# A one-core transformer tower on Trainium2: q and k in shared strips, paired low-tail products, expert biases off TensorE

## The chip, the cores and the metric

The kernel runs on one core of one Trainium2 chip. The metric is the device time of one execution in microseconds (us); lower is better. The profile comes from one further execution. Engines: PE is TensorE (matmuls), PEld its weight load, DVE is VectorE, ACT is ScalarE, POOL is GpSimd, SP issues most DMAs.

## The reference, cut to what matters

128 sequences of 128 tokens, width 192. An embedding, an attention block, and a block with attention, a dense MLP and four experts of which each token uses two.

```python
emb = jnp.take(WT, input_seq, axis=0)                       # token 0 gives zeros
# attention, 12 heads of 16
qkv = x @ w_qkv + b_qkv
scores = jnp.einsum('bhqd,bhkd->bhqk', q * scale, k)
out = jnp.einsum('bhqk,bhkd->bhqd', jax.nn.softmax(scores), v)
...
x = x + ctx @ out_w.T + out_b
x = x + jax.nn.gelu(x @ mlp_w1 + mlp_b1, approximate=False) @ mlp_w2 + mlp_b2
xm = _ln(x, ln2_g, ln2_b)
topv, topi = jax.lax.top_k(xm @ gate_w.T + gate_b, 2)       # comb: softmax over the two, else 0
for e in range(4):
    he = jax.nn.gelu(xm @ exp_w1[e] + exp_b1[e], approximate=False)
    oe = he @ exp_w2[e] + exp_b2[e]
    moe_out = moe_out + comb[..., e:e + 1] * oe
...
h = h + _L0_attn_ref(_layernorm(h), ...)
h = h + _L0_ffn_ref(_layernorm(h), ...)
```

## The kernel before

**Tiling.** Four sequences make a group: 512 token columns. There are 32 groups. All weights stay in SBUF. A projection from width 192 is done in f32r as a sum of high and low parts: the 128 head rows of the input are split into xa0/fa0 (high) and xa1/fa1 (low), and the 64 tail rows into xa2/fa2 (high, held twice, in rows 0:64 and 64:128) and xa3/fa3 (low, rows 0:64, the rest zero). The weights are split likewise; the tile `tail` holds the high part of the 64 tail rows in rows 0:64 and the low part in rows 64:128. `weights_first` (L815 to L819) makes one 128x512 output out of five products of 512 columns; `tokens_first` (L824 to L828) makes a 128x192 output out of five of 192 columns. The fifth product of each multiplies by the tile whose lower half is zero.

**Attention of a group** has two layers L. Per layer: statistics and normalising (DVE, with the reciprocal root on POOL), `turn` (eight PE transposes into PSUM, then ACT makes high parts and DVE low parts), `qk` (six outputs of 128x512: a head takes a strip of 32 rows, of which 16 are used, and q and k have three outputs each), `v`, five `peak` steps (scores of a sequence, 12 products in four row strips at L880, their maximum at L656 on DVE, transposed back at L891 and added to q), five `prob` steps (scores again at L905, exp on ACT, product with v at L917), `ctx` (transpose at L923, divided on DVE), `back` and `out`. The last step `hand` turns the result for the feed-forward part.

**Feed-forward of a group** has five blocks b, the MLP and four experts. `up` (b, m) is one `weights_first` into one of two PSUM banks U, followed by a gelu on ACT (L512). `down` (b, t) sums six products of `hid` and w2 (L969) in the one bank DB, and DVE adds it to the result xf. For an expert a product of `ones` and `eb2` (L965) puts the expert's bias into DB first, and DVE (L722) scales all by the token's share `comb`. `gate`, `rank` and `share` make `comb`.

**Order.** The program first runs the attention of group 0 alone, then 31 times the attention of one group merged with the feed-forward part of the group before (one outside, 30 in a loop), and last the feed-forward part of group 31 alone. Within the merge, a hand-written string ORDER says for every step whether attention (A) or feed-forward (F) comes next, and all engines follow the same string. Each engine runs its own instructions strictly in that order and waits on semaphores. SP loads the ids of the next group once the gather of this one has landed, and stores xf when the last `down` is added.

## Time and profile before

| | us |
|---|---|
| three runs, median (lowest to highest) | 4779.26 (4778.47 to 4786.93) |
| the profiled execution, its own time | 4785.65 |
| its span, first to last instruction | 4783.9 |
| attention of group 0 alone (from 72.0 to 210.9) | 138.9 |
| 31 merged groups (from 210.9 to 4684.8) | 4473.9 |
| feed-forward of group 31 alone | 99.1 |

PE is busy for 94% of the span, PEld 80%, DVE 46%, ACT 40%, POOL 11%. The three engines besides PE are never near full over a group. PE is read as follows: the length of a matmul in the timeline includes its way through the array, so two matmuls in a row overlap in the timeline, and what one costs is the distance from its start to the next one's start.

### The profile page before, as it was taken

Reading aid. Unit: us, or ns where it says so; the run is one execution under the profiler, and the core shown is the slowest. Engines: PE = TensorE matmul, PEld = TensorE weight load, DVE = VectorE, ACT = ScalarE, POOL = GpSimd, SP = SyncE. Lnnn points to the kernel's source line nnn. Section 1 sums busy time; section 2 is a strip of 40 time slices with the busy share of each in tenths; the row PEclk is TensorE's granted clock in tenths of the full one; section 3 lists DMA queues with packets and bytes.
Section 4 is the critical chain, followed back from the end, with each engine's and each line's share of the span. In section 5 each row is a group of like instructions: output and inputs, shape, how many; then the busy total and the mean of one; then the engine's idle time right before and its main releaser. Section 6 shows DMA issues by size and latency. Waiting matters only on the chain.

```text
span 4783.9 us, 100196 instructions
## 1 busy us (share of the span) xinstructions
PE 4503.7 (94%) x39744; PEld 3841.2 (80%) x39744; DVE 2182.4 (46%) x4908; ACT 1903.2 (40%) x2330; POOL 529.0 (11%) x536
## 2 busy tenths in 40 slices
PE   5799999999999999999999999999999999999998
PEld 4588888888888888888888888888888888878887
DVE  4444444444444444444444444444444444444441
ACT  0244343444443444443443443443443443433442
POOL 1101101101101011101011101011101011011000
PEclk8799999999999999999999999999999999999999
DMA  3000000000000000000000000000000000000000
GB/s 86 4 8 5 8 5 8 8 8 4 8 5 8 8 6 6 7 6 8 8 5 7 5 8 8 8 5 7 5 8 8 8 5 7 5 8 8 8 1 7
DMA packets 41083, 41.33 MB, mean 9 GB/s; under 512 B 12914, under 2 KB 36850, under 8 KB 40692
## 3 DMA queue, kind: packets, MB, share of 16 engines
q1 hardware_dynamic: 34548, 22.43, 1.7%
q0 software_dynamic: 6144, 12.59, 1.0%
q8 instruction: 379, 6.21, 0.5%
q14 instruction: 12, 0.10, 0.0%
HBM read 22.42 MB, written 12.58 MB: 7 GB/s over the span
## 4 chain that ended last, share of the span: by engine, by line
PE 77%; DVE 9%; issue 7%; ACT 3%; POOL 2%; DVEq 0%; SPq 0%; ACTq 0%; DMA 0%; POOLq 0%
PE db L969 18%; PE u L815 5%; PE att L880 5%; PE att L905 5%; PE ob L917 4%; PE u L818 4%; PE u L819 4%; PE u L817 4%; PE u L816 4%; DVE top L656 2%; PE att L815 2%; PE ob L923 2%; PE att L817 2%; PE att L818 2%; PE att L816 2%
## 5 line engine op out<-in xcount | busy, mean ns | idle before, releaser
L969 PE MATMUL db<-w,hid 128*128 128x192 f32 x7680 | 1370.7, 328 | 35.6 <-DVE xf L715 35.6
L512 ACT ACTIVATE hid<-u,b 128x512 f32<-128x512 f32 x960 | 657.6, 688 | 1607.7 <-PE u L819 1605.9
L969 PEld LDWEIGHTS db<-w,hid 128*128 128x128 f32 x7680 | 1235.1, 190 | 62.2 <-DVE xf L715 54.8
L656 DVE TENSOR_REDUCE top<-att 128x12 f32<-128x1536 f32 x256 | 450.3, 1759 | 306.9 <-PE att L880 306.9
L815 PE MATMUL u<-fa,w_hi 128*128 128x512 f32 x960 | 453.3, 472 | 60.0 <-issue 40.6
L484 ACT ACTIVATE prob<-att 128x1536 f32<-128x1536 f32 x256 | 371.7, 1452 | 236.7 <-PE att L905 235.7
L722 DVE SCALAR_TENSOR_TENSOR xf<-db,comb,xf 128x192 f32<-128x192 f32 x512 | 212.8, 416 | 546.8 <-PE db L969 546.8
L412 POOL TENSOR_SCALAR a_ve<-a_mv 128x4 f32<-128x4 f32 x96 | 22.0, 229 | 3413.7 <-DVE a_mv L589 3413.7
L819 PE MATMUL u<-fa,w_tail 128*128 128x512 f32 x960 | 391.4, 408 | 0.0
L818 PE MATMUL u<-fa,w_tail 128*128 128x512 f32 x960 | 391.3, 408 | 0.0
L817 PE MATMUL u<-fa,w_lo 128*128 128x512 f32 x960 | 391.1, 407 | 0.0
L816 PE MATMUL u<-fa,w_hi 128*128 128x512 f32 x960 | 389.6, 406 | 0.0
L880 PEld LDWEIGHTS att<-k,q 32*128 32x128 f32 x6144 | 202.3, 192 | 106.9 <-issue 76.1
L815 PEld LDWEIGHTS u<-fa,w_hi 128*128 128x128 f32 x960 | 187.7, 196 | 124.1 <-issue 86.1
L670 DVE COPY raw<-ob 128x384 f32<-128x384 f32 x256 | 142.7, 558 | 312.1 <-PE ob L917 312.1
L905 PE MATMUL att<-q,k 32*128 32x128 f32 x6144 | 248.2, 291 | 23.2 <-ACT prob L484 23.2
L880 PE MATMUL att<-k,q 32*128 32x128 f32 x6144 | 251.8, 294 | 16.9 <-DVE top L656 15.5
L905 PEld LDWEIGHTS att<-q,k 32*128 32x128 f32 x6144 | 198.7, 189 | 72.9 <-issue 39.9
L917 PE MATMUL ob<-prob,val 128*32 128x128 f32 x6144 | 224.1, 279 | 1.6 <-DVE nx L680 1.6
L819 PEld LDWEIGHTS u<-fa,w_tail 128*128 128x128 f32 x960 | 188.6, 196 | 45.2
L817 PEld LDWEIGHTS u<-fa,w_lo 128*128 128x128 f32 x960 | 188.1, 196 | 45.2
L818 PEld LDWEIGHTS u<-fa,w_tail 128*128 128x128 f32 x960 | 188.3, 196 | 43.9
(181 smaller groups left out, 6983.9 us busy)
## 6 DMA issues: line engine op xcount, KB each, us to landing
out<-xf SPq DMA_DIRECT2D x128, 96.0 KB, 1.6
w<-in_exp_w SPq DMA_DIRECT2D x4, 576.0 KB, 10.2
emb<-in_table,idx POOLq DMA_INDIRECT x128, 2.6
hid<-in_exp_w SPq DMA_DIRECT2D x4, 384.0 KB, 4.7
hid<-in_exp_w SPq DMA_DIRECT2D x8, 192.0 KB, 4.2
hid<-in_qk_w SPq DMA_DIRECT2D x2, 384.0 KB, 4.6
hid<-in_qk_w SPq DMA_DIRECT2D x4, 192.0 KB, 5.0
w<-in_mlp_w SPq DMA_DIRECT2D x1, 576.0 KB, 7.6
```

The source lines that it names most:

```text
L484: act.activation(prob[:, i % 2, :, :], A[:, :, 0:CW], ACT.Exp, scale=SCALE).then_inc(exp_done, 1)
L512: act.activation(hid[:, b % 2, i, :], U[u % 2][:, :], ACT.Gelu, bias=b1[:, b, i:i + 1]).then_inc(gelu_done, 1)
L656: dve.tensor_reduce(top[:, i % 2, :, :].rearrange("p c (j r) -> p j c r", j=J)[:, :, :, D], A[:, :, 0:CW].rearrange("p j (c n) -> p j c n" ...
L815: pe.matmul(dst, w.hi[:, cols], x[0][:, :], start=True, stop=False)
L816: pe.matmul(dst, w.hi[:, cols], x[1][:, :], start=False, stop=False)
L817: pe.matmul(dst, w.lo[:, cols], x[0][:, :], start=False, stop=False)
L818: pe.matmul(dst, w.tail[:, cols], x[2][:, :], start=False, stop=False)
L819: return pe.matmul(dst, w.tail[:, cols], x[3][:, :], start=False, stop=True)
L880: mm = pe.matmul(A[:, j, c * P:(c + 1) * P], q[rows, c, tok], k[rows, c, tok], start=True, stop=True)
L905: mm = pe.matmul(A[:, j, c * P:(c + 1) * P], k[rows, c, tok], q[rows, c, tok], start=True, stop=True)
L917: mm = pe.matmul(OB[SR * j:SR * (j + 1), c * P:(c + 1) * P], val[:, i - 1, J * c + j, :], prob[:, (i - 1) % 2, j, c * P:(c + 1) * P], star ...
L969: mm = pe.matmul(dst, hid[:, b % 2, m, tok], w2[b][:, m, :], start=(b == 0 and m == 0), stop=(m == MH - 1))
```

## The change

It has six parts.

1. **q and k share strips.** `strips` on the host interleaves q and k of a head in one strip of 32 rows (16 of q, 16 of k), so that a layer has three `qk` outputs in place of six (QK is C = 3). ACT reads each output twice: once times `front` (1 for the q rows, 0 for the k rows) plus a bias into q, once times `back` into `kback`; DVE then moves the k rows to the q rows with a shuffle within 32 partitions into k.
2. **Paired last products.** The fifth product has now 64 rows instead of 128: xa3/fa3 hold the low tail twice, and the tail weights lie for even output chunks in rows 0:64 and for odd ones in rows 64:128. `low_tail` of an even chunk and of the next, odd chunk stand behind each other, in the two halves of the array's rows and in two PSUM banks. So an even `up` starts the next one's bank, and it waits for both banks' gelus.
3. **Expert biases on POOL.** The `ones` by `eb2` products at L965 are gone. POOL forms the sum of comb times bias in `eb` (steps `sum`, seven operations of 768 columns), and adds it in `total` (four of 192 columns) after the last `down` of each sequence; SP's store waits for that.
4. **Heads first, finer waits.** The transposes of the heads come ahead of the tails', ACT writes the tails twice into a wider SBUF row (`twice`, EW = 256 columns) so that one transpose of 128 columns yields both copies, and PE waits for each high or low part just ahead of the product that reads it.
5. **`hand` turns into attention's banks** (A[:, 0] and A[:, 1]), the feed-forward `turn` into U[1] and DB.
6. **A new ORDER**, with the eight new steps.

The diff, cut to its core:

```diff
+                elif step == "sum":
+                    mine = eb2[:, i, :].unsqueeze(1).to_broadcast([P, T, E])
+                    share = comb[:, :, i:i + 1].to_broadcast([P, T, E])
+                    if i == 0:
+                        pool.wait_ge(comb_ready, count(comb_ready, g, 1))
+                        if any_yet(final, g, 0):
+                            pool.wait_ge(final, count(final, g, 0))
+                        pool.tensor_tensor(out=eb[:, :, :], in0=mine, in1=share, op=ALU.mult).then_inc(bias_sum, 1)
+                    else:
+                        if i == 1:
+                            pool.wait_ge(f_tr, count(f_tr, g, 4))
+                        pool.wait_ge(bias_sum, count(bias_sum, g, i))
+                        part = n3[:, :, 0:E]
+                        pool.tensor_tensor(out=part, in0=mine, in1=share, op=ALU.mult).then_inc(bias_part, 1)
+                        pool.wait_ge(bias_part, count(bias_part, g, i))
+                        pool.tensor_tensor(out=eb[:, :, :], in0=eb[:, :, :], in1=part, op=ALU.add).then_inc(bias_sum, 1)
+                elif step == "total":
+                    if i == 0:
+                        pool.wait_ge(bias_sum, count(bias_sum, g, NEXP))
+                    pool.wait_ge(dn_out, count(dn_out, g, DN - T + i + 1))
+                    pool.tensor_tensor(out=xf[:, i, :], in0=xf[:, i, :], in1=eb[:, i, :], op=ALU.add).then_inc(final, 1)
...
+                if step == "turn" or step == "back":
+                    n = 2 * L + (0 if step == "turn" else 1)
+                    if step == "turn":
+                        act.wait_ge(nx_ready, count(nx_ready, g, L + 1))
+                    else:
+                        act.wait_ge(ctx_out, count(ctx_out, g, T * (L + 1)))
+                    twice(nx).then_inc(nx_twice, 1)
+                    act.wait_ge(att_tr, count(att_tr, g, 2 * n + 1))
+                    if step == "back":
+                        act.wait_ge(v_done, count(v_done, g, 2 * L + 2))
+                    elif any_yet(op_done, g, 2 * L):
                         act.wait_ge(op_done, count(op_done, g, 2 * L))
-                    act.activation(xa[2][0:EB, :], A[0:EB, 1, :], ACT.Copy).then_inc(att_hi, 1)
-                    act.activation(xa[2][EB:P, :], A[0:EB, 1, :], ACT.Copy).then_inc(att_hi, 1)
-                    act.wait_ge(att_tr, count(att_tr, g, 4 * L + 2))
                     act.activation(xa[0][:, :], A[:, 0, :], ACT.Copy).then_inc(att_hi, 1)
+                    act.wait_ge(att_tr, count(att_tr, g, 2 * n + 2))
+                    act.activation(xa[2][:, :], A[:, 1, :], ACT.Copy).then_inc(att_hi, 1)
...
-                    dst, c, bk, n = ((q, 0, 2, 0), (q, 2, 0, 2), (k, 1, 2, 4))[i]
-                    act.wait_ge(qk_done, count(qk_done, g, QK * L + n + 1))
-                    act.activation(dst[:, c, :], A[:, bk, :], ACT.Identity,
-                                   bias=qkb[L][:, n:n + 1]).then_inc(qk_act, 1)
+                    src = A[:, (2, 3, 0)[i], :]
+                    act.wait_ge(qk_done, count(qk_done, g, C * L + i + 1))
+                    if i == 0 and any_yet(st_done, g, T * L):
+                        act.wait_ge(st_done, count(st_done, g, T * L))
+                    act.activation(q[:, i, :], src, ACT.Identity, bias=qb[L][:, i:i + 1],
+                                   scale=front[:, 0:1]).then_inc(q_out, 1)
+                    if any_yet(k_out, g, C * (L - 1) + i + 1):
+                        act.wait_ge(k_out, count(k_out, g, C * (L - 1) + i + 1))
+                    act.activation(kback[:, i, :], src, ACT.Identity, bias=kb[L][:, i:i + 1],
+                                   scale=back[:, 0:1]).then_inc(kback_out, 1)
...
+            def twice(x):
+                return act.activation(x[:, :, E:EW], x[:, :, P:E], ACT.Copy)
...
-                    dst, c, bk, n = ((q, 1, 3, 1), (k, 0, 1, 3), (k, 2, 3, 5))[i]
-                    dve.wait_ge(qk_done, count(qk_done, g, QK * L + n + 1))
-                    dve.tensor_scalar(dst[:, c, :], A[:, bk, :], qkb[L][:, n:n + 1], None, ALU.add).then_inc(qk_dve, 1)
+                    if i == 0 and any_yet(st_done, g, T * L):
+                        dve.wait_ge(st_done, count(st_done, g, T * L))
+                    dve.wait_ge(kback_out, count(kback_out, g, C * L + i + 1))
+                    apart(dve, g)
+                    dve.stream_shuffle(k[:, i, :], kback[:, i, :], K_ROWS).then_inc(k_out, 1)
...
+            def head_products(dst, w, c, x, start, hi=None, lo=None):
+                cols = slice(c * P, (c + 1) * P)
+                if hi is not None:
+                    pe.wait_ge(*hi)
+                pe.matmul(dst, w.hi[:, cols], x[0][:, :], start=start, stop=False)
                 pe.matmul(dst, w.lo[:, cols], x[0][:, :], start=False, stop=False)
-                pe.matmul(dst, w.tail[:, cols], x[2][:, :], start=False, stop=False)
-                return pe.matmul(dst, w.tail[:, cols], x[3][:, :], start=False, stop=True)
-
-            def tokens_first(dst, x, t, w, c0, m):
+                if lo is not None:
+                    pe.wait_ge(*lo)
+                return pe.matmul(dst, w.hi[:, cols], x[1][:, :], start=False, stop=False)
+            def high_tail(dst, w, c, x, stop):
+                return pe.matmul(dst, w.tail[:, c * P:(c + 1) * P], x[2][:, :], start=False, stop=stop)
+            def four_products(dst, w, c, x, start, stop):
+                head_products(dst, w, c, x, start)
+                return high_tail(dst, w, c, x, stop)
+            def low_tail(dst, w, c, x, start, stop):
+                half = slice(EB * (c % 2), EB * (c % 2) + EB)
+                return pe.matmul(dst, w.tail[half, c * P:(c + 1) * P], x[3][half, :], start=start, stop=stop)
...
                 elif step == "qk":
                     if i == 0:
-                        pe.wait_ge(att_lo, count(att_lo, g, 4 * L + 2))
                         if any_yet(res_done, g, 2 * L):
                             pe.wait_ge(res_done, count(res_done, g, 2 * L))
-                    elif i == 2:
-                        pe.wait_ge(qk_act, count(qk_act, g, C * L + 1))
-                    weights_first(A[:, (2, 0, 2)[i], :], wqk[L], 2 * i * P, P, xa).then_inc(qk_done, 1)
-                    if i == 2:
-                        pe.wait_ge(qk_dve, count(qk_dve, g, C * L + 1))
-                    weights_first(A[:, (3, 1, 3)[i], :], wqk[L], (2 * i + 1) * P, P, xa).then_inc(qk_done, 1)
+                    dst = A[:, (2, 3, 0)[i], :]
+                    if i == 0:
+                        head_products(dst, wqk[L], 0, xa, True, hi=(att_hi, count(att_hi, g, 4 * L + 1)),
+                                      lo=(att_lo, count(att_lo, g, 4 * L + 1)))
+                        pe.wait_ge(att_hi, count(att_hi, g, 4 * L + 2))
+                        high_tail(dst, wqk[L], 0, xa, False)
+                        pe.wait_ge(att_lo, count(att_lo, g, 4 * L + 2))
+                        low_tail(dst, wqk[L], 0, xa, False, True).then_inc(qk_done, 1)
+                        low_tail(A[:, 3, :], wqk[L], 1, xa, True, False)
+                    elif i == 1:
+                        four_products(dst, wqk[L], 1, xa, False, True).then_inc(qk_done, 1)
+                    else:
+                        four_products(dst, wqk[L], 2, xa, True, False)
+                        low_tail(dst, wqk[L], 2, xa, False, True).then_inc(qk_done, 1)
...
+                    if i % 2 == 0:
+                        if any_yet(gelu_done, g, u - 1):
+                            pe.wait_ge(gelu_done, count(gelu_done, g, u - 1))
+                        n = {0: 0, MH: 2}.get(u)
+                        if n is not None:
+                            head_products(U[0][:, :], w1[b], i, fa, True, hi=(f_hi, count(f_hi, g, n + 1)),
+                                          lo=(f_lo, count(f_lo, g, n + 1)))
+                            pe.wait_ge(f_hi, count(f_hi, g, n + 2))
+                            high_tail(U[0][:, :], w1[b], i, fa, False)
+                            pe.wait_ge(f_lo, count(f_lo, g, n + 2))
+                        else:
+                            four_products(U[0][:, :], w1[b], i, fa, True, False)
+                        if any_yet(gelu_done, g, u):
+                            pe.wait_ge(gelu_done, count(gelu_done, g, u))
+                        apart(pe, g)
+                        low_tail(U[0][:, :], w1[b], i, fa, False, True).then_inc(up_done, 1)
+                        low_tail(U[1][:, :], w1[b], i + 1, fa, True, False)
+                    else:
+                        four_products(U[1][:, :], w1[b], i, fa, False, True).then_inc(up_done, 1)
...
-                    if b > 0:
-                        pe.matmul(dst, ones[:, :], eb2[:, b - 1, :], start=True, stop=False)
...
-                    apart(pe, g)
-                    tails_to_columns(U[1], r0).then_inc(f_tr, 1)
-                    heads_to_columns(U[0], r0).then_inc(f_tr, 1)
+                    heads_to_columns(A[:, 0, :], r0).then_inc(f_tr, 1)
+                    pe.wait_ge(f_twice, count(f_twice, g, 1))
+                    tails_to_columns(A[:, 1, :], r0).then_inc(f_tr, 1)
...
     def strips(a):
-        out = np.zeros(a.shape[:-1] + (2 * H, SR), a.dtype)
-        out[..., 0:D] = a[..., 0:2 * E].reshape(a.shape[:-1] + (2 * H, D))
-        return out.reshape(a.shape[:-1] + (2 * H * SR,))
+        both = a[..., 0:2 * E].reshape(a.shape[:-1] + (2, H, D))
+        return np.moveaxis(both, -3, -2).reshape(a.shape[:-1] + (2 * E,))
...
-ORDER = "AAFFFFAFFFFAFFFAFAAFAAFAFFFFAFFFAFFAFFAAFAFAAFAAFAFAFAFAFFAAAFFFAFAFFAFFAAAAAFAFAFAFAFAAFAAAFAAFAFAFAFAFAAFAF"
+ORDER = "AFFFFFAFFFAFAFFAFAAAAFAFFFFFAFFAFAFFAAFAFFAAFAAFFAFAFFAFFAFFAAFAFFAFAFFAFAAAAAFAFFAFAFAFFAAFFFAFAAAAFAFAFAFFAFAFAFAFF"
```

PE in the second layer's `qk`, first merged group, before (the first two of six outputs; wqk1 are the projection's weights, xa0 and xa1 the heads' high and low part, xa2 and xa3 the tails', att the PSUM banks):

```order
L815 MATMUL att<-xa0,wqk1_hi 128x512
L816 MATMUL att<-xa1,wqk1_hi 128x512
L817 MATMUL att<-xa0,wqk1_lo 128x512
L818 MATMUL att<-xa2,wqk1_tail 128x512
L819 MATMUL att<-xa3,wqk1_tail 128x512
L815 MATMUL att<-xa0,wqk1_hi 128x512
L816 MATMUL att<-xa1,wqk1_hi 128x512
L817 MATMUL att<-xa0,wqk1_lo 128x512
L818 MATMUL att<-xa2,wqk1_tail 128x512
L819 MATMUL att<-xa3,wqk1_tail 128x512
```

The same place in the change (the first output and the second of three):

```order
L871 MATMUL att<-xa0,wqk1_hi 128x512
L872 MATMUL att<-xa0,wqk1_lo 128x512
L875 MATMUL att<-xa1,wqk1_hi 128x512
L879 MATMUL att<-xa2,wqk1_tail 128x512
L889 MATMUL att<-xa3,wqk1_tail 128x512 x2
L871 MATMUL att<-xa0,wqk1_hi 128x512
L872 MATMUL att<-xa0,wqk1_lo 128x512
L875 MATMUL att<-xa1,wqk1_hi 128x512
L879 MATMUL att<-xa2,wqk1_tail 128x512
```

The row L889 x2 is the pair: the last product of the first output and that of the second, which then has four more. Before, each output had its own five.

PE among the experts, first merged group, before (u0 and u1 are the gelu banks, w1_4 and w2_3 weights of two experts, L880 the scores of a sequence):

```order
L815 MATMUL u0<-fa0,w1_4_hi 128x512
L816 MATMUL u0<-fa1,w1_4_hi 128x512
L817 MATMUL u0<-fa0,w1_4_lo 128x512
L818 MATMUL u0<-fa2,w1_4_tail 128x512
L819 MATMUL u0<-fa3,w1_4_tail 128x512
L880 MATMUL att<-k,q 128x128 x12
L965 MATMUL db<-eb2,ones 128x192
L969 MATMUL db<-w2_3,hid 128x192 x6
L880 MATMUL att<-k,q 128x128 x12
L891 MATMUL ob<-ident,top 128x128 x3
```

And in the change (L964 are the scores, L975 their transposed maxima):

```order
L871 MATMUL u0<-fa0,w1_4_hi 128x512
L872 MATMUL u0<-fa0,w1_4_lo 128x512
L875 MATMUL u0<-fa1,w1_4_hi 128x512
L879 MATMUL u0<-fa2,w1_4_tail 128x512
L889 MATMUL u0<-fa3,w1_4_tail 128x512
L889 MATMUL u1<-fa3,w1_4_tail 128x512
L964 MATMUL att<-k,q 128x128 x12
L975 MATMUL ob<-ident,top 128x128 x3
L1067 MATMUL db<-w2_3,hid 128x192 x6
```

The `ones` product L965 ahead of `down` (L969, now L1067) is gone, and an even `up` ends with two products L889, of which the second opens u1.

POOL at the end of the second layer and over the loop's turn, before (L426 are the four gathers of the next group):

```order
L443 TENSOR_TENSOR r0<-r0,ob1 128x768
L369 UNCONDITIONAL_BRANCH
L369 ISA
L423 REGISTER_ALU
L426 DMA emb<-in_table,idx 128x192 x4
L410 ISA
L412 TENSOR_SCALAR a_ve<-a_mv 128x4
L417 TENSOR_TENSOR a_rs<-a_ve,mhalf 128x4
```

And in the change (L440 the gathers, L494 the four `total` steps):

```order
L457 TENSOR_TENSOR r0<-r0,ob1 128x4x192
L494 TENSOR_TENSOR xf<-xf,eb 128x192 x4
L382 UNCONDITIONAL_BRANCH
L382 ISA
L437 REGISTER_ALU
L440 DMA emb<-in_table,idx 128x192 x4
L463 ISA
L465 REGISTER_ALU
L466 TENSOR_TENSOR xf<-r0,mb2 128x768
```

The gathers stood right behind the r0 addition of the `v` step; they now stand behind the four `total` additions, the last of which waits for the last `down` of the group.

## Rows read from the trace of the kernel before

**Rows 1.** The page: span, and the clock granted in 40 slices (tenths of full speed):
```profile
span 4783.9 us, 100196 instructions
...
PEclk8799999999999999999999999999999999999999
```

**Rows 2.** Busy time in stretches: the first attention alone, the merged loop, 3.3 us inside it:
```profile
core 0: us, PE busy (x) PEld busy (x) DVE busy (x) ACT busy (x) POOL busy (x), PEclk, DMA share, GB/s
...
72.00:210.90 138.90, 92.39 (x814) 72.35 (x815) 52.07 (x105) 27.88 (x32) 11.98 (x14) 0.66 0.01 4
210.90:4684.80 4473.90, 4296.66 (x38378) 3665.70 (x38377) 2075.01 (x4668) 1850.79 (x2263) 500.54 (x490) 0.99 0.02 7
...
2409.00:2412.30 3.30, 3.30 (x10) 2.56 (x8) 1.42 (x7) 0.69 (x1) 0.00 (x0) 0.50 0.00 0
```

**Rows 3.** Timeline of PE: start us, length us, engine, line, operation, tiles, count [idle]:
```profile
2419.66 0.40 PE L819 MATMUL u<-fa,w_tail 128*128 128x512 f32 x1
2419.99 0.95 PE L880 MATMUL att<-k,q 32*128 32x128 f32 x24
2420.87 0.55 PE L891 MATMUL ob<-ident,top 128*128 128x128 f32 x3
2421.17 0.34 PE L965 MATMUL db<-eb,ones 128*128 128x192 f32 x1
2421.34 2.13 PE L969 MATMUL db<-w,hid 128*128 128x192 f32 x12
2423.18 0.53 PE L815 MATMUL u<-fa,w_hi 128*128 128x512 f32 x1
2423.55 0.39 PE L816 MATMUL u<-fa,w_hi 128*128 128x512 f32 x1
2423.78 0.39 PE L817 MATMUL u<-fa,w_lo 128*128 128x512 f32 x1
...
2447.36 0.26 PE L965 MATMUL db<-eb,ones 128*128 128x192 f32 x1
2447.45 2.13 PE L969 MATMUL db<-w,hid 128*128 128x192 f32 x12
```

**Rows 4.** Timeline of PE inside the stretch of half clock of rows 2:
```profile
2409.31 0.63 PE L817 MATMUL u<-fa,w_lo 128*128 128x512 f32 x1
2409.73 0.63 PE L818 MATMUL u<-fa,w_tail 128*128 128x512 f32 x1
```

**Rows 5.** What PE waited for: us in total, times, longest us:
```profile
PE att L839 <- DVE nx L596: 30.8, 32, 13.0
```

**Rows 6.** Groups by line: out<-in shapes xcount | busy us, mean ns | idle before, releaser:
```profile
L656 DVE TENSOR_REDUCE top<-att 128x12 f32<-128x1536 f32 x256 | 450.3, 1759 | 306.9 <-PE att L880 306.9
...
L670 DVE COPY raw<-ob 128x384 f32<-128x384 f32 x256 | 142.7, 558 | 312.1 <-PE ob L917 312.1
...
L636 DVE TENSOR_TENSOR xa<-att,xa 128x512 fp32r<-128x512 f32 x128 | 87.9, 687 | 0.0
...
L478 ACT ACTIVATE q<-att,qkb 128x512 f32<-128x512 f32 x128 | 88.3, 690 | 273.0 <-PE att L819 273.0
...
L443 POOL TENSOR_TENSOR r<-emb,ob 128x768 f32<-128x768 f32 x32 | 58.7, 1835 | 1.4 <-DVE nx L596 1.4
```

**Rows 7.** Timeline of POOL, the four gathers of one group:
```profile
2464.36 1.11 POOL L426 DMA_INDIRECT emb<-in_table,idx  x1 [0.83 <-POOL r L443]
...
2468.28 0.95 POOL L426 DMA_INDIRECT emb<-in_table,idx  x1 [0.30 <-issue]
```

**Rows 8.** The page's DMA issues: median us to landing last:
```profile
emb<-in_table,idx POOLq DMA_INDIRECT x128, 2.6
```

**Rows 9.** Timeline where one group ends and the next begins:
```profile
2519.69 1.00 DVE L611 TENSOR_SCALAR emb<-emb,keep 128x192 f32<-128x192 f32 x4
...
2520.69 0.49 PE L815 MATMUL u<-fa,w_hi 128*128 128x512 f32 x1 [1.78 <-issue]
...
2524.08 2.70 DVE L596 TENSOR_SCALAR nx<-emb,a_mv,a_rs 128x192 f32<-128x192 f32 x4 [1.68 <-POOL a_rs L417]
```

215 lines of the change are left out of this document (114 added, 101 removed).

## The prediction

> **What bounds the kernel now.** I read the stretches first: the 31 merged groups take 4473.9 us [rows 2], 144.3 us each, and PE is busy for 4296.7 of them, so it idles 177.2 us, or 5.7 us a group. No other engine is busy for half of the stretch. Then the clock: PE has 0.99 of it in the loop and 0.5 only in short stretches such as 2409.0 to 2412.3, once in most groups [rows 1, 2]; there two 512-column products start 0.42 us apart [rows 4] against 0.23 at full clock [rows 3], so a stretch of 3.3 us costs some 1.5 us. So a merged group is about 137 us of matmuls at full clock, 1.6 of slow clock and 5.7 of waiting. What PE no longer issues is gained, until something that it covered comes late. Before the loop 138.9 us are the attention of group 0 alone, at 0.66 of the clock [rows 2], where PE mostly waits.
>
> **What a product costs.** By distances between starts [rows 3]: 512 columns in f32r 0.23 us (2423.55 to 2423.78); the six f32 products of a `down` 1.84 (2421.34 to 2423.18); a `ones` product 0.17 behind f32 transposes (2421.17 to 2421.34) and 0.09 behind an f32r product (2447.36 to 2447.45). A form that uses only some of the array's rows costs beside its own time: the last full product ahead of the scores, which use strips of 32 rows, takes 0.33 in place of 0.23 (2419.66 to 2419.99). The 24 score passes take 0.88 (to 2420.87); in six rounds of four strips at about 0.107 each (transposes of 128 columns take 0.30 for three, 2420.87 to 2421.17) they would take 0.64. So strips do run side by side, and going in and out costs between 0.10 (entry alone) and 0.34 (0.10 + 0.88 - 0.64). I take 0.2 for one excursion, since the score passes also reload weights between rounds, which a pair of 512 columns needs once.
>
> The Trainium skill, TensorEngine Tiling, Key Properties, speaks against the pairing: changing the tiling mode drains TensorE. The 0.10 us ahead of the scores agrees. By it step 2 below saves 0.5 us a group, without any drain it would save 15 x 0.233 = 3.5.
>
> **Step 1, q and k.** Two layers, six outputs of five products: 60 x 0.233 = 14.0 us a group. Now 24 full products (5.6 us) and, per layer, one pair and one single half product, each an excursion of 0.23 + 0.2: four of 0.43, 1.7 us. Saved 6.7 us (6.1 to 7.1 for excursions of 0.34 to 0.10).
>
> ACT does two reads of 512 columns per output in place of one (0.69 each, [rows 6]), twelve instead of six a group, so 4.1 us more on an engine at 41%. DVE's shuffle of 128x512 has no row: DVE's subtraction on 512 columns takes 0.687 and its copy of 384 columns 0.558 [rows 6], so I bound it by half and twice the first, 0.35 and 1.4, and take 0.7, one pass over as many columns. The Trainium skill, VectorE: DVE Perf Modes, the perf-mode tier table, gives about 2400 ns for 2048 columns, an estimate of 0.6 us for these; it would not move the sum. ACT's last k rows come 2 x 0.69 us after the output, later than one read each on two engines before, so the way from the last `qk` to the first `peak` is about 1.4 us longer; PE has 2.2 us of `v` (20 products) and a turn or a `down` there.
>
> **Step 2, pairs.** Thirty fifth products were 30 x 0.233 = 7.0 us. Fifteen pairs, side by side, cost 15 x (0.233 + 0.2) = 6.5. Saved 0.5 us, with 2.0 at an excursion of 0.10 and -1.6 at 0.34. The pairing nearly pays for its own mode changes and little more. The new wait for both banks' gelus lets four products (0.93 us) pass first, about a gelu's length with its way, so I count 0.2 us a group.
>
> **Step 3, `ones`.** Sixteen a group, 0.09 to 0.17 each, most behind f32 work: 16 x 0.15 = 2.4 us (1.4 to 2.7). POOL takes seven operations of 768 columns at 1.835 [rows 6], 12.8 us, and four of a quarter, 2 us: from 11 to some 26 us of 137, between `share` and the end, with the next thing that it owes anyone (statistics of layer 2) some 45 us later. Hidden. What isn't free is its queue: the gathers of the next group stood behind the r0 addition, 50 us ahead of their use, and now stand behind the last `total`. From the end of the last `down`: DVE add 0.4, `total` 0.6, fourth gather issued 3.9 later [rows 7] and landed after 2.6 [rows 8], from the first emb operation to the start of normalising 4.4 [rows 9], normalising 1.5 to 2.7 [rows 9], handovers 0.5: 13.9 to 15.1 us. PE in that time: `hand` 0.8, the loop's turn 1.8 [rows 9], six `up` (24 x 0.233 + 3 x 0.43 = 6.9), three `down` (5.5): 15.0. It just fits; I count nothing, and 31 us for each us that it is over.
>
> **Step 4, waits.** With 9.6 us less on PE, and by the new order, I went through the places where PE waits for a round trip. (a) Scores to the next scores need 0.88 + 1.76 [rows 6] + 0.3 = 2.9 us; two of the gaps in layer 1 hold one `up` only (0.88 + 0.30 + 0.93 to 1.4): +1.2. (b) In layer 2 the steps `prob` 2, `ctx` 1, `prob` 3 stand with nothing between: copy 0.56 [rows 6] and handovers: +1.0. (c) The first `peak` of layer 1, where DVE has three shuffles, normalising, two v adds and two low parts in a row: +1.2. (d) The turn of layer 2 is covered by three `up` and three `down`, 9.2 us instead of 9.7, and PE already waits 0.6 a group there (30.8 less the first 13.0, over 31, [rows 5]): +0.5. Against it, finer waits at five turns, where the first product no longer waits for both low parts (each 0.69): -1.2 where the wait isn't covered, and the gap at the loop's turn (1.78, [rows 9]) stays. With 0.2 of step 2 and some slack that takes up a part: +2.3 a group, from -1 to +6. The slow clock: the light stretch of `v`, turn, scores and `gate` gets denser; +0.4 (0 to +1.5).
>
> **Outside the loop.** Group 0's attention loses 32 products' time, two thirds of the time at 0.42, so 10 us, and some copies; ACT's second read gives 3 back. With shorter set-up for half as many q/k columns and the last feed-forward part (-3): -20 us (-10 to -28).
>
> **Sum.** Per group 6.7 + 0.5 + 2.4 - 2.3 - 0.4 = 6.9 us; 31 x 6.9 = 214; with 20 outside 234. The profiled execution took 4785.65, 1.8 us over its span of 4783.9 [rows 1]; it would become 4552. The median of the runs is 6.4 us under the profiled one: 4545.
>
> **Rivals.**
> - *Free excursions.* The halves overlap with the full products around them and no drain is seen. Against it stands the 0.33 in rows 3; for it, that 64-row halves may overlap more than 32-row strips. 15 + 4 excursions x 0.2 x 31 = 118 us more: 4427. The Trainium skill, TensorE: Matmul & The Clock Gate, Part 3, gives such packing nearly the span of one product, some 4 ns per tile more, which is this case.
> - *The cover is gone.* The DVE and ACT round trips that the 9.6 us covered take the place of half of it, and a second slow stretch a group appears. For it: 5.7 us of idle already, five steps of attention per layer that wait for each other. Waits +5 instead of 2.3 and clock +1.7: 4.0 x 31 = 124: 4669. Halves that run one after the other (the change doesn't do what it says) give nearly the same: 17 pairs x 0.233 x 31 = 123 us. The 24 passes in 0.88 us speak against that.
> - *Slower: the gathers.* Emb is late, and every group waits for its first turn. Price 31 us for each us past the cover. The 234 us are eaten when the way from the last `down` to the first turn is 7.5 us over PE's 15.0, at 22.5 us; at 24 us 9 x 31 = 279 us give 4824. It needs a landing of over 10 us in place of 2.6 [rows 8], or idle DVE time of that size.
>
> **Chances.** Forecast (4470 to 4620) 0.53; free excursions (4380 to 4470) 0.17; cover gone or halves in a row (4620 to 4760) 0.25; the gathers (over 4789) 0.04; and 0.01 for about no change. A measurement of this kernel can tell some 0.2% (10 us) from no change. Range 4400 to 4685: it leaves out a part of the free case and the upper end of the third. Faster 0.95, same 0.01, slower 0.04.
>
> **What would show it.** In the profile of the changed kernel: `qk` and `up` with 24 and 120 full products a group 0.23 us apart; the two L889 of a pair starting within 0.01 us (else they are serial); from the start of the last full product before a pair to the first one behind it 0.66 (0.233 twice and 0.2) against 0.47 if excursions are free and 0.9 if serial; no L965; POOL some 31 us a group; L911 of layer 1 without a wait (else the gathers); PE idle about 8 us a group; slow stretches one to two a group. The prediction is wrong if a merged group isn't between 134 and 141 us. The terms that I know least are the 0.2 us and the 2.3 us.

## The result, and the profile after

| | before | after |
|---|---|---|
| median of the runs, us | 4782.3 (4778.47 to 4786.93) | 4581.61 (4577.27 to 4583.44) |
| ratio, with its 95% interval | | 0.958 (0.956 to 0.960) |
| the profiled execution, its span, us | 4785.65, 4783.9 | 4581.38, 4579.6 |
| one merged group, us | 144.33 | 138.70 |
| PE idle per merged group, us | 5.8 | 5.6 |

The kernel became 4.2% faster, 201 us; the forecast was 4545 us, 37 us lower. The period of a merged group is the distance between the first and the last of 32 equal POOL additions (L458 before, L472 after), divided by 31: (4504.4 - 204.8)/31 = 138.70 after. PE's idle time per group is what is missing in PE's busy time between 300 and 4200 us, divided by the groups in it: before (3900 - 3743.8)/27.0 = 5.8, after (3900 - 3742.0)/28.1 = 5.6. A third number is used below, the slow clock: (1 - granted clock) x span, 115 us before and 0.027 x 4579.6 = 124 us after. It counts the whole span. In the 31 periods alone half clock is granted for 122 us in the trace before and for 173 after, which costs 61 and 86 us, or 2.0 and 2.8 a group; ahead of the first period it costs less than before, 34 us in place of 48. Where a group is spoken of below, the slow clock is that of the 31 periods.

The page of the kernel after, beside [rows 1]:

```profile
span 4579.6 us, 98679 instructions
...
PE 4315.4 (94%) x38260; PEld 3475.1 (76%) x38260; DVE 2122.3 (46%) x5107; ACT 1991.9 (43%) x2522; POOL 967.4 (21%) x887
...
PEclk9799999999999999999999999999999999999999
```

PE is still the bound. POOL has gone from 11% to 21% and reaches no limit. The stretches of [rows 2], group 0's attention and the merged loop:

```profile
65.00:204.80 139.80, 97.90 (x885) 74.53 (x886) 60.64 (x146) 39.42 (x52) 15.73 (x17) 0.76 0.01 4
204.80:4504.40 4299.60, 4121.73 (x36923) 3319.13 (x36921) 2015.24 (x4845) 1931.62 (x2442) 926.68 (x832) 0.98 0.03 7
```

Now the pair, in the timeline of PE after, beside [rows 3]. The second L871 starts the second output's four products:

```profile
2397.69 0.39 PE L875 MATMUL u<-fa,w_hi 128*128 128x512 f32 x1
...
2397.92 0.39 PE L879 MATMUL u<-fa,w_tail 128*128 128x512 f32 x1
...
2398.24 0.50 PE L889 MATMUL u<-fa,w_tail 64*128 64x512 f32 x2
...
2398.67 0.50 PE L871 MATMUL u<-fa,w_hi 128*128 128x512 f32 x1
...
2399.01 0.39 PE L872 MATMUL u<-fa,w_lo 128*128 128x512 f32 x1
```

L875 to L879 is the undisturbed distance, 0.23 us. Each of the next three is longer: 0.32 to the pair, 0.43 for the pair, 0.34 for the first full product behind it. That is 1.09 where three undisturbed steps take 0.70, so this excursion costs 0.39 us; 0.2 were assumed. The two halves do run side by side: two matmuls of 0.496 us each fill 0.50 us of the line together, so they start within 0.01 us. From the last full product to the first one behind the pair it is 0.75 us, against 0.66 in the forecast, 0.47 for free excursions and 0.9 for halves in a row. The last cost, 0.11 behind the pair, isn't in that distance.

The Trainium skill, TensorE: Matmul & The Clock Gate, Part 3, has tiles start some 4 ns apart, and the trace agrees within its 0.01 us. By its span alone a pair would cost one product; the 0.43 for the pair and the 0.09 and 0.11 around it say otherwise. The Trainium skill, TensorEngine Tiling (Array Packing), Key Properties, has a change of mode drain the engine, which is the direction that the 0.39 has.

The groups of [rows 6] in the kernel after, and the new ones:

```profile
L489 POOL TENSOR_TENSOR eb<-eb,n 128x768 f32<-128x768 f32 x96 | 175.4, 1827 | 7.5
...
L526 ACT ACTIVATE kback<-att,kb,back 128x512 f32<-128x512 f32 x192 | 150.4, 783 | 0.0
...
L696 DVE STREAM_SHUFFLE k<-kback 128x512 f32<-128x512 f32 x192 | 142.4, 741 | 1.6
...
L494 POOL TENSOR_TENSOR xf<-xf,eb 128x192 f32<-128x192 f32 x128 | 75.6, 591 | 1636.5 <-DVE xf L776 1636.5
```

ACT's reads of q and k take 0.78 us in place of 0.69, the shuffle 0.74 (taken: 0.7). Neither engine is near full.

Last, the waits of PE. First the kernel before, what PE waited for, us in total, times, longest us (rows that stand beside [rows 5]):

```profile
PE u L815 <- issue: 40.6, 22, 2.1
PE db L969 <- DVE xf L715: 35.6, 65, 0.7
...
PE ob L891 <- DVE q L663: 27.8, 33, 1.6
PE ob L923 <- DVE raw L670: 26.5, 39, 0.7
PE att L905 <- ACT prob L484: 23.2, 32, 1.6
PE att L880 <- DVE top L656: 15.5, 37, 1.9
PE u L815 <- DVE fa L706: 13.6, 11, 1.8
PE att L824 <- DVE xa L636: 10.2, 32, 1.8
```

And the kernel after:

```profile
PE u L871 <- issue: 63.0, 29, 2.5
...
PE db L1067 <- DVE xf L769: 29.5, 65, 0.7
PE ob L1007 <- DVE raw L725: 26.5, 39, 0.7
PE att L989 <- ACT prob L532: 26.5, 32, 1.6
PE att L964 <- DVE top L711: 24.6, 37, 1.9
PE att L911 <- DVE nx L649: 21.3, 2, 12.0
PE att L964 <- DVE val L701: 11.1, 33, 1.1
...
PE ob L975 <- DVE q L718: 3.2, 2, 1.6
...
PE att L900 <- DVE xa L686: 0.3, 1, 0.3
```

The wait for q ahead of the transposed maxima fell from 27.8 to 3.2, that for the low part of `out` (xa) from 10.2 to 0.3. The rows "issue" and "DVE fa" before stand at one place, the first `up` behind the loop's turn, and only the last releaser differs: in the 31 periods that place took 50.7 us before and 63.7 after. L911 waits for nx only outside the loop. Whether the gathers just fit is seen in the timeline of the kernel after, where one group ends and the next begins, beside [rows 7] and [rows 9]:

```profile
2392.12 2.14 PE L1067 MATMUL db<-w,hid 128*128 128x192 f32 x12
...
2394.80 0.59 POOL L494 TENSOR_TENSOR xf<-xf,eb 128x192 f32<-128x192 f32 x1 [3.59 <-DVE xf L776]
...
2397.13 0.49 PE L871 MATMUL u<-fa,w_hi 128*128 128x512 f32 x1 [1.99 <-issue]
...
2399.88 0.95 POOL L440 DMA_INDIRECT emb<-in_table,idx  x1 [0.30 <-issue]
...
2402.72 1.01 DVE L664 TENSOR_SCALAR emb<-emb,keep 128x192 f32<-128x192 f32 x4 [5.68 <-DMA emb<-in_table,idx]
...
2409.52 0.36 DVE L769 TENSOR_TENSOR xf<-db,xf 128x192 f32<-128x192 f32 x1 [2.31 <-PE db L1067]
2409.79 1.24 DVE L649 TENSOR_SCALAR nx<-emb,a_mv,a_rs 128x192 f32<-128x192 f32 x4
...
2411.98 0.60 PE L911 MATMUL att<-ident,nx 128*128 128x128 f32 x4
```

The last `down` ends at 2394.26, and nx is ready at 2411.03, 16.8 us later; PE comes to its `turn` 0.95 us after that. Both ways are longer than forecast (13.9 to 15.1, and 15.0), and they fit. DVE normalises at 2409.79 because the addition of the second `down` (L769) stands ahead of it in its queue, not because emb came late.

### The profile page after: what moved, and what is told of

Its sections match the earlier page's. It is cut to its first block, busy times and chain, and to the rows that moved or that the text cites. A ratio compares the mean times of both kernels' runs of the same rounds, so it can differ in the third digit from the quotient of the medians.

```text
span 4579.6 us, 98679 instructions
## 1 busy us (share of the span) xinstructions
PE 4315.4 (94%) x38260; PEld 3475.1 (76%) x38260; DVE 2122.3 (46%) x5107; ACT 1991.9 (43%) x2522; POOL 967.4 (21%) x887
## 4 chain that ended last, share of the span: by engine, by line
PE 80%; DVE 8%; issue 8%; ACT 2%; POOL 1%; SPq 0%; DMA 0%; DVEq 0%; ACTq 0%; POOLq 0%
PE db L1067 26%; PE u L871 6%; PE att L989 5%; PE u L875 5%; PE u L872 5%; PE u L879 5%; PE att L964 4%; PE ob L1001 4%; PE u L889 4%; DVE top L711 3%; PE ob L1007 2%; PE ob L975 2%; PE att L911 2%; PE att L917 1%; ACT prob L532 1%
## 5 line engine op out<-in xcount | busy, mean ns | idle before, releaser
L1067 PE MATMUL db<-w,hid 128*128 128x192 f32 x7680 | 1387.8, 331 | 36.7 <-DVE xf L769 29.5
L1067 PEld LDWEIGHTS db<-w,hid 128*128 128x128 f32 x7680 | 1239.5, 190 | 119.7 <-DVE xf L769 48.7
L871 PE MATMUL u<-fa,w_hi 128*128 128x512 f32 x960 | 478.5, 498 | 63.7 <-issue 63.0
L494 POOL TENSOR_TENSOR xf<-xf,eb 128x192 f32<-128x192 f32 x128 | 75.6, 591 | 1636.5 <-DVE xf L776 1636.5
L875 PE MATMUL u<-fa,w_hi 128*128 128x512 f32 x960 | 397.9, 415 | 0.1
L879 PE MATMUL u<-fa,w_tail 128*128 128x512 f32 x960 | 396.9, 413 | 0.0
L871 PEld LDWEIGHTS u<-fa,w_hi 128*128 128x128 f32 x960 | 188.9, 197 | 159.5 <-issue 136.6
L964 PEld LDWEIGHTS att<-k,q 32*128 32x128 f32 x6144 | 203.4, 193 | 120.1 <-DVE top L711 64.7
L964 PE MATMUL att<-k,q 32*128 32x128 f32 x6144 | 253.0, 295 | 40.9 <-DVE top L711 24.6
L989 PE MATMUL att<-q,k 32*128 32x128 f32 x6144 | 246.8, 290 | 26.5 <-ACT prob L532 26.5
L989 PEld LDWEIGHTS att<-q,k 32*128 32x128 f32 x6144 | 197.5, 188 | 80.6 <-ACT prob L532 41.7
L889 PE MATMUL u<-fa,w_tail 64*128 64x512 f32 x960 | 249.2, 514 | 1.7 <-ACT hid L557 1.7
L889 PEld LDWEIGHTS u<-fa,w_tail 64*128 64x128 f32 x960 | 94.1, 190 | 187.4 <-issue 180.8
L875 PEld LDWEIGHTS u<-fa,w_hi 128*128 128x128 f32 x960 | 191.4, 199 | 47.5 <-DVE fa L757 1.3
L879 PEld LDWEIGHTS u<-fa,w_tail 128*128 128x128 f32 x960 | 191.6, 200 | 46.5
L426 POOL TENSOR_SCALAR a_ve<-a_mv 128x4 f32<-128x4 f32 x96 | 21.9, 228 | 964.0 <-DVE a_mv L642 964.0
```

The costliest lines, as they stand in the source:

```text
L871: pe.matmul(dst, w.hi[:, cols], x[0][:, :], start=start, stop=False)
L875: return pe.matmul(dst, w.hi[:, cols], x[1][:, :], start=False, stop=False)
L879: return pe.matmul(dst, w.tail[:, c * P:(c + 1) * P], x[2][:, :], start=False, stop=stop)
L889: return pe.matmul(dst, w.tail[half, c * P:(c + 1) * P], x[3][half, :], start=start, stop=stop)
L964: mm = pe.matmul(A[:, j, c * P:(c + 1) * P], q[rows, c, tok], k[rows, c, tok], start=True, stop=True)
L989: mm = pe.matmul(A[:, j, c * P:(c + 1) * P], k[rows, c, tok], q[rows, c, tok], start=True, stop=True)
```

## The experiments

All times are medians of four to ten runs. They were taken in three sets, in which the kernel before took 4785.53 us (e1 to e4), 4779.57 (e5 to e8) and 4769.24 (e9 to e11); the ratios are to it, and kernels of different sets are compared by them. Period, PE idle and slow clock (of the whole span) are read as above from each kernel's profile.

| | us | ratio (interval) | period | idle a group | slow clock |
|---|---|---|---|---|---|
| after | 4581.61 | 0.958 (0.956 to 0.960) | 138.70 | 5.6 | 124 |
| full rows (e1) | 4514.24 | 0.943 (0.941 to 0.946) | 136.42 | 6.6 | 99 |
| own five, full rows (e2) | 4510.54 | 0.942 (0.940 to 0.945) | 136.12 | 6.9 | 108 |
| own five, half rows (e3) | 4873.22 | 1.018 (1.015 to 1.021) | 147.68 | 5.1 | 132 |
| before without `ones` (e4) | 4744.85 | 0.991 (0.989 to 0.994) | 143.02 | 6.5 | 109 |
| after, old order (e5) | 4778.93 | 1.000 (0.999 to 1.001) | 145.01 | 11.8 | 143 |
| after, coarse waits (e6) | 4693.73 | 0.983 (0.981 to 0.985) | 141.72 | 7.2 | 178 |
| e2 with the old order (e7) | 4728.84 | 0.989 (0.987 to 0.991) | 143.59 | 12.5 | 171 |
| e2, two groups a turn (e8) | 4465.50 | 0.934 (0.932 to 0.936) | 134.96 | 6.1 | 80 |
| after without POOL's sums (e9) | 4580.84 | 0.960 (0.958 to 0.962) | 138.91 | 5.7 | 142 |
| e9 with the old order (e10) | 4635.75 | 0.971 (0.969 to 0.974) | 140.59 | 8.6 | 102 |
| e2, four groups a turn (e11) | 4451.91 | 0.933 (0.931 to 0.935) | 134.58 | 5.7 | 71 |

**Are the half-row products worth it?** Three kernels vary only their rows and their pairing. e1 gives every fifth product all 128 rows (the other half adds the low part of the weights times the low tail, a term that the change leaves out), and leaves everything else:

```diff
-                half = slice(EB * (c % 2), EB * (c % 2) + EB)
-                return pe.matmul(dst, w.tail[half, c * P:(c + 1) * P], x[3][half, :], start=start, stop=stop)
+                return pe.matmul(dst, w.tail[:, c * P:(c + 1) * P], x[3][:, :], start=start, stop=stop)
```

> The changed kernel, but each low_tail product uses all 128 rows (low tail in both halves times high and low weights, so low by low is added too); the order of the products stays. In the changed kernel's trace the last full product ahead of a pair takes 0.327 us instead of 0.232, the second half product 0.427 instead of 0.232, the first full one behind it some 0.1 more. Theory A (going into half rows and out again costs 0.39 us, more than a pair saves): a pair goes from 0.63 to 0.47 us, a single half from 0.63 to 0.23: 17 x 0.16 + 2 x 0.39 = 3.5 us a group less, some 110 us in all, 4470. Rival B (an excursion costs 0.2, as forecast; the missing time lies elsewhere): about 17 x 0.03 - 2 x 0.2 = 0.1 us a group more or none, 4580. Rival C (A, but the lost cover comes back as waits, half of it): 4525.

It is 67 us faster than the change. The period falls by 2.3 us, though idle rises by 1.0, and the slow clock falls by 28 us in the 31 periods, 0.9 a group. So the matmuls themselves became cheaper by 2.3 + 1.0 - 0.9 = 2.4 us. A group has 19 excursions (15 pairs of `up`, and a pair and a single per layer in `qk`), and full rows cost 17 products more: 19 excursions = 2.4 + 17 x 0.233 = 6.4 us, or 0.34 us each. Rival C is near to this outcome, with 4525: a part of the gain comes back as waits. Those for val grow from 11.1 to 25.9 us, and the turn of layer 2 waits for nx again in every group (29.9 us in 32 waits, where the change has 21.3 in 2, both ahead of the loop).

e2 also gives each output its own five products again, and each bank its own wait for the gelu:

```diff
-                        low_tail(A[:, 3, :], wqk[L], 1, xa, True, False)
...
-                        four_products(dst, wqk[L], 1, xa, False, True).then_inc(qk_done, 1)
+                        four_products(dst, wqk[L], 1, xa, True, False)
+                        low_tail(dst, wqk[L], 1, xa, False, True).then_inc(qk_done, 1)
...
-                        if any_yet(gelu_done, g, u):
-                            pe.wait_ge(gelu_done, count(gelu_done, g, u))
-                        apart(pe, g)
                         low_tail(U[0][:, :], w1[b], i, fa, False, True).then_inc(up_done, 1)
-                        low_tail(U[1][:, :], w1[b], i + 1, fa, True, False)
                     else:
-                        four_products(U[1][:, :], w1[b], i, fa, False, True).then_inc(up_done, 1)
+                        if any_yet(gelu_done, g, u - 1):
+                            pe.wait_ge(gelu_done, count(gelu_done, g, u - 1))
+                        four_products(U[1][:, :], w1[b], i, fa, True, False)
+                        low_tail(U[1][:, :], w1[b], i, fa, False, True).then_inc(up_done, 1)
```

> As the kernel with all 128 rows, and each output has its own five products, none opened ahead in the other bank, so each waits for its own bank alone. Theory A: the same PE work, 4470; the early wait for both banks' gelus costs 0.2 us a group at most, so at most 6 us less than that kernel. Rival (the early wait binds): 30 us less than it or more.

It stands 4 us under e1, within the two intervals: the earlier wait for both gelus costs next to nothing under this order (one wait of 1.7 us in the whole trace of the change). e3 is e2 with the half rows kept, so that no half product has a partner.

> The changed kernel with half-row products, but unpaired: each output ends with its own 64-row product, so 36 excursions a group in place of 19 and no two halves side by side. Theory A (0.39 us an excursion): each of 17 pairs becomes two singles, 0.63 us more: 10.7 us a group, 330 us, about 4915. Rival B (0.2 us): 17 x 0.43 = 7.3 us a group, 227 us, about 4810. Rival D (halves side by side save nothing): 17 x 0.39 or 0.2, 205 or 105 us, 4790 or 4690.

It has 36 excursions in place of 19, and 17 products that no longer hide behind another. Against the change the period rises by 8.98 us; less idle (-0.5) and more slow clock (0.1 a group) leave 9.3 us: (9.3 - 17 x 0.233)/17 = 0.31 us an excursion. That lies between the 4915 of theory A and the 4810 of rival B. Against e2, from which it differs only in the rows of the fifth products, 11.6 us more of period, 1.8 less idle and 1.1 more slow clock leave 12.3 us for 36 excursions, 0.34 each. The trace gave 0.39 for a pair among plain products, the kernels 0.34, 0.34 and 0.31. A part of the difference is seen in the trace of e3, where a half product stands ahead of the scores, which make a change of their own:

```profile
2449.16 0.40 PE L879 MATMUL u<-fa,w_tail 128*128 128x512 f32 x1
2449.49 0.50 PE L889 MATMUL u<-fa,w_tail 64*128 64x512 f32 x1
2449.92 0.95 PE L964 MATMUL att<-k,q 32*128 32x128 f32 x24
```

From the last full product to the scores it is 0.76 us. Before, with a full fifth product, the same way was 0.23 + 0.33 [rows 3], so this excursion costs 0.20. Three of the 19 in the change stand ahead of the scores: (16 x 0.39 + 3 x 0.20)/19 = 0.36, an estimate from two places. All these averages lie above the 0.2 that was taken, and a pair costs about 0.233 + 0.34 = 0.57, more than the 0.47 of the two products that it replaces.

**What the `ones` products were worth.** The kernel before without them, and so without the experts' output bias:

```diff
-                    if b > 0:
-                        pe.matmul(dst, ones[:, :], eb2[:, b - 1, :], start=True, stop=False)
...
-                        mm = pe.matmul(dst, hid[:, b % 2, m, tok], w2[b][:, m, :], start=(b == 0 and m == 0),
+                        mm = pe.matmul(dst, hid[:, b % 2, m, tok], w2[b][:, m, :], start=(m == 0),
```

> The kernel before without the sixteen ones by eb2 products of a group; the experts' output bias is left out. Theory: they cost 0.15 us each on PE: 2.4 us a group, 77 us in all, 4705. Rival (PE waits for DVE behind them anyway): half of it or less, 4745 to 4782.

The gain is 40 us, half of what the theory had and at the edge of the rival. The period falls by 1.31 us while idle rises by 0.7 and the slow clock falls by 0.3, so the work removed was 1.7 us a group, 0.11 for each of 16, and over a third of it came back as waits.

**What the order carries.** e5 is the change with the string ORDER of the kernel before, the eight new steps put in at the places that their data ask for:

```diff
-ORDER = "AFFFFFAFFFAFAFFAFAAAAFAFFFFFAFFAFAFFAAFAFFAAFAAFFAFAFFAFFAFFAAFAFFAFAFFAFAAAAAFAFFAFAFAFFAAFFFAFAAAAFAFAFAFFAFAFAFAFF"
+ORDER = "AAFFFFAFFFFAFFFAFAAFAAFAFFFFAFFFAFFAFFFAAFFAFAAFFAAFAFFAFAFAFFAAAFFFAFAFFAFFAAAAAFAFAFAFAFAAFAAAFAAFAFAFAFAFFAAFFAFFF"
```

> The changed kernel with the ORDER string of the kernel before, to which only the eight new steps (sum, total) are added in their places. The forecast had 2.3 us a group more waiting by the loss of cover; the changed kernel shows some 0.8 us a group less than the kernel before. Theory A (the new order is what kept the waits down): with the old order 2 to 4 us a group more waiting, 4645 to 4705. Rival B (the finer waits and the shorter way through high and low parts did it, the order little): 4570 to 4600.

The whole gain is gone: 4778.93 against 4779.57 for the kernel before beside it. Idle rises by 6.2 us a group, more than either expectation had. PE's waits in e5, then e5's timeline over the loop's turn:

```profile
PE db L1067 <- DVE xf L769: 132.3, 65, 6.4
...
PE u L911 <- DVE n L649: 42.1, 32, 4.8
```

```profile
2503.30 0.95 POOL L440 DMA_INDIRECT emb<-in_table,idx  x1 [0.30 <-issue]
...
2506.04 1.01 DVE L664 TENSOR_SCALAR emb<-emb,keep 128x192 f32<-128x192 f32 x4 [7.67 <-DMA emb<-in_table,idx]
...
2508.70 2.11 PE L1067 MATMUL db<-w,hid 128*128 128x192 f32 x12
...
2510.30 1.79 POOL L466 TENSOR_TENSOR xf<-r,mb 128x768 f32<-128x768 f32 x1
2510.42 2.66 DVE L649 TENSOR_SCALAR nx<-emb,a_mv,a_rs 128x192 f32<-128x192 f32 x4 [1.67 <-POOL a_rs L431]
...
2513.00 0.34 DVE L769 TENSOR_TENSOR xf<-db,xf 128x192 f32<-128x192 f32 x1
...
2513.40 2.91 PE L1067 MATMUL db<-w,hid 128*128 128x192 f32 x8 [2.59 <-DVE xf L769]
```

The old order puts the normalising of the next group ahead of the addition of the first `down` in DVE's queue. The normalising waits for the chain that begins with the late gathers, starts at 2510.42, and the addition behind it comes at 2513.00; PE, whose one DB bank is full, waits 2.59 us. PE never waited directly for the embedding. Two more kernels test that. Both leave out POOL's bias sums and `total` (and so the experts' output bias), so that the gathers go out early; SP's store then waits for DVE's last addition, and DVE's `norm`, which waited for the first sum, waits for the turn instead. e9 has the new order:

```diff
-                    sp.wait_ge(final, count(final, g, t + 1))
+                    sp.wait_ge(dn_out, count(dn_out, g, DN - T + t + 1))
...
-                elif step == "sum":
...
-                elif step == "total":
-                    if i == 0:
-                        pool.wait_ge(bias_sum, count(bias_sum, g, NEXP))
-                    pool.wait_ge(dn_out, count(dn_out, g, DN - T + i + 1))
-                    pool.tensor_tensor(out=xf[:, i, :], in0=xf[:, i, :], in1=eb[:, i, :], op=ALU.add).then_inc(final, 1)
```

> The changed kernel without the POOL steps sum and total; the experts' output bias is left out, and the store waits for the last down's addition, so the gathers of the next group are no longer queued behind the total steps. In the changed kernel's trace normalising of the next group ends 0.95 us before the first turn needs it, and POOL is owed nothing while it sums. Theory: both are hidden, 4575 to 4585. Rival (POOL's 15 us a group disturb DVE, or the late gather costs): 1 us a group or more, under 4550.

Nothing changes: 0.960 against 0.958, with intervals that overlap. Under the new order POOL's 440 us of new work and the late gathers are hidden. e10 is the same with the ORDER line of e5.

> The same with the ORDER of the kernel before. With the sums it took 4779; in its trace PE waits 132 us in all at down for DVE's addition (30 before), since DVE stands in the statistics step, up to 7.7 us, for rows of emb whose gather came behind total. Theory A (the late gather under an order that asks for emb early is what the old order costs): 4 us a group and more back, 4600 to 4655. Rival B (the old order costs through other waits): above 4720.

4635.75 us, 143 less than e5 (2.9% by the ratios). The wait that carried it is back where it was, and with it 41 us of slow clock are gone (143 in e5, 102 here). PE's waits in e10:

```profile
PE db L1046 <- DVE xf L748: 29.2, 65, 0.5
```

132.3 - 29.2 = 103 us of that wait and 41 us of clock are about all of it (the profiled runs lie 135 us apart). DVE waits 233.4 us for the gathers in e5 and not at all in e10. The length of the normalising is not the cause: it is 2.7 us in both, in 31 of the 32 groups. e10 takes out POOL's sums along with the lateness, so the sums' own load under the old order is not tested by itself. What is left against e9 is 55 us, 8.6 us of idle a group in place of 5.7: the old order's other waits, of which the largest new ones are

```profile
PE u L890 <- DVE n L628: 42.3, 32, 4.8
...
PE u L868 <- ACT hid L536: 32.3, 32, 2.2
...
PE att L896 <- ACT nx L518: 20.6, 32, 0.6
```

The second is the wait of a pair for both banks' gelus, 2.3 us in all in e9: what it costs is decided by the order. e7, the old order on e2, was to tell how much of e5's loss came with the pairs:

> The kernel with five full-row products per output (4510 measured) with the ORDER of the kernel before. If the old order costs 2 to 4 us a group there too: 4570 to 4635. Rival: the old order was made for outputs of five products each and fits this kernel as well as the new one: 4490 to 4530.

Both expectations missed. 4728.84 us is 218 over e2, where e5 is 197 over the change, so the loss did not come with the pairs: with the same order and cheaper products in front of the turn, the same wait grew from 132 to 167 us. How the turn comes to wait in e5 is what e9 and e10 above show.

**What the finer waits carry.** In e6 the first product of `qk`, of `out` and of the first two `up` waits for the last low part, as before; the order is the new one:

```diff
                     if i == 0:
+                        pe.wait_ge(att_lo, count(att_lo, g, 4 * L + 2))
...
                     if i == 0:
+                        pe.wait_ge(att_lo, count(att_lo, g, 4 * L + 4))
...
                         if n is not None:
+                            pe.wait_ge(f_lo, count(f_lo, g, n + 2))
```

> The changed kernel, but the first product of qk, out and of the two turned up steps waits for all four parts, as before, rather than each for its own. Theory A (the finer waits pay where a turn isn't covered: the loop's turn and the first up of the experts): 0.5 to 1.2 us a group more, 16 to 37 us, 4598 to 4620. Rival B (every turn is covered, or the loop's own turn hides it): under 0.2 us a group, 4577 to 4587.

It costs 112 us, several times what was expected. The period rises by 3.0 us: 1.6 of idle, and 1.2 of slow clock (123 us in the 31 periods, 86 in the change); the other 19 of the 112 us lie outside them. PE's waits in e6:

```profile
PE u L871 <- DVE fa L760: 89.7, 63, 2.6
...
PE att L871 <- DVE xa L689: 24.5, 33, 1.4
```

The first row takes the place of the 63.0 us of issue wait in after, so it adds 27 us, the second all of its 24. In the 31 periods the granted clock falls to 0.5 in 35 stretches before, 45 in the change and 55 in e6; there are two or more of them in 9, 15 and 24 of the periods. So these waits cost a second time, through the clock: 37 us, where e9, whose waits are those of the change, differs from it by 7. That they bring more such stretches is what the kernels show; why the stretches come where they do was not tried.

**A version that beats both.** With the loop's turn as the largest wait (63.0 us), e8 is e2 with two groups in one turn of the loop, and e11 with four:

```diff
-            with eng.Fori(2, groups) as g:
-                both(g, g - 1)
+            with eng.Fori(1, groups // 2) as h:
+                both(2 * h, 2 * h - 1)
+                both(2 * h + 1, 2 * h)
```

> The same kernel (4510 measured) with two groups per turn of the loop, 15 turns in place of 30. In the changed kernel's trace the first product behind a turn starts 2.1 us after the end of the last transposes, 1.7 us after its high part is there, with nothing named that it waits for. Theory A (the turn itself, the branch and what follows it, costs 1.5 us): 15 x 1.5 = 22 us less, 4488. Rival B (what is waited for is the high and low parts): no change, 4505 to 4515. Rival C (twice the code, more to be fetched): slower.

> Five full-row products per output, four groups per turn of the loop, 7 turns (three groups outside). Two groups per turn gave 45 us less than one (4465 against 4510), 3 us for each turn saved, twice what the wait at the turn shows; the slow-clock time fell too. Theory A (3 us a turn): 8 turns fewer, 24 us less, 4441. Rival B (only the 1.5 us of waiting scale, the clock's part was a chance of the period): 4453 to 4465. Rival C (code fetch): slower than 4465.

e8 gains 45 us on e2 with the intervals apart, twice what theory A had. PE's waits in e8:

```profile
PE u L872 <- issue: 33.1, 14, 2.6
...
PE u L872 <- ACT fa L548: 7.9, 17, 0.5
```

The issue wait is half (64.0 in e2), 31 us less. Where no branch stands between two groups any more the same product waits for its high part, 7.9/17 = 0.46 us in place of 33.1/14 = 2.4 with the branch, so the place as a whole gives 24 us. The slow clock is 28 us less, with 20 stretches in the 31 periods in place of 34. e11 has 14.3 us of issue wait left and the lowest time of all, 4451.91 us, but its ratio of 0.933 cannot be told from e8's 0.934. Either is about 6.6% under the kernel before and about 2.5% under the change.

## Why the prediction was right or wrong

The direction, the bound and the mechanism of the forecast case held. The saving of a group was forecast at 6.9 us and is 5.63. The two terms that the prediction said it knew least both missed, in opposite directions: 3.4 us a group less work saved than forecast, and 2.5 us fewer waits. That the time came within 1% is in part luck; with the work term alone wrong it would have been some 4650 us.

- **What a product costs: "I take 0.2 for one excursion".** This step failed. The trace shows 0.39, e1 0.34 and e3 0.31 to 0.34, near or past the upper end of the bounds of 0.10 to 0.34. The score passes, from which the 0.2 was taken, are strips with transposes behind them; the 0.34 that the same rows allowed was the nearer one; that a pair reloads its weights only once did not make it cheaper. PE's work per group fell by 144.33 - 5.8 = 138.5 to 138.70 - 5.6 = 133.1, which with 0.8 more slow clock is 6.2 us, where steps 1 to 3 promised 9.6. With 1.7 for `ones` the rest, 4.5 us, gives (14.0 + 7.0 - 5.6 - 4.5)/19 = 0.57 for a product with its excursion, so 0.34 for the excursion, as in e1. That is 2.7 us of the 3.4 missing.
- **Step 1, q and k.** 14.0 - 5.6 - 4 x 0.57 = 6.1 us in place of 6.7. The shuffle of 0.74 fits, ACT's second read was 0.78, not 0.69, and both are hidden: the waits for val, 11.1 us in 33, are all that the later k costs.
- **Step 2, pairs.** Forecast as saving 0.5, it loses: 15 x 0.57 = 8.6 against 7.0, 1.6 us. e1 shows that one edit away the same kernel is 67 us faster. The lower bound of -1.6 was given, but not taken. The 0.2 a group for the wait for both banks' gelus was 1.7 us in the whole trace.
- **Step 3, `ones`.** 2.4 us forecast, 1.7 measured in e4, inside its bounds. POOL's sums are hidden (e9); the step's "from 11 to some 26 us of 137" took POOL's 11% for us, and its last paragraph has the right 31, measured 926.7/31 = 29.9. "It just fits; I count nothing" was right with 0.95 us to spare, though both sides of that sum were 2 to 3 us short: the loop's turn took 2.0, six `up` with pairs were dearer, and the normalising stood behind a `down` addition.
- **Step 4, "+2.3 a group".** This failed too: idle went from 5.8 to 5.6. Of (a) to (d), top cost 0.3 us a group, not 1.2; the waits of L1007 and L989 rose by 0 and 0.1, where (b) had 1.0; (c) is the wait for val, 0.3, not 1.2; and (d) is gone, not +0.5. It had been 0.3 before and not 0.6: 9.3 of the 30.8 us stand in the attention of group 0. Against them the wait for q gave back 0.8, which I had not seen, the finer waits of `out` 0.2, and the first `up` behind the loop's turn took 0.4 more. (All these are of the 31 periods; with (d) they add up to the 0.2.) e6 is where the finer waits show: without them 1.6 us more idle (1.2 forecast) and 1.2 of clock (none forecast). Under the old order idle does rise, to 8.6 us a group in e10, 2.8 more than before, but at other places than those priced: top is 22.9 us in all there (15.5 before), prob 26.7 (23.2), val 2.0 (1.5), nx 32.3 (30.8). The three rows shown behind e10 make up the 2.8. So the places were wrong under either order, and I had read the new one only for places that lose. The slow clock took 0.8 (0.4 forecast, within its bounds).
- **Outside the loop.** The span lost 204.3 us, the 31 periods 174.5: 30 us in place of 20.
- **Sum.** 31 x (3.4 less work and 0.4 more slow clock, against 2.5 fewer waits) = 40 us too much, less 10 outside, and the median lies 0.2 over the profiled run where I took 6.4 under it: the 37 us of the miss.
- **Rivals.** Free excursions: refuted by the 0.39. Cover gone: 4669 was not reached and idle did not rise, but the second slow stretch came in 15 of the 31 periods (9 before), and e6 shows the whole mechanism, more idle and more slow stretches. Halves in a row: refuted by the start of both halves within 0.01 us. The gathers were given 0.04 and did not decide, yet e5 and e10 show them at 143 us, just one order string away, through DVE's queue and not at the first turn, where the prediction looked for them.
